# Moving the skew of two DRAM round trips from the load to the store, and loading the value rows in two halves

**Trace summary.** How to read it: one execution, slowest core, us unless ns; L and a number is a source line. 1 busy time by engine, 2 the same in 40 slices (tenths; PEclk the granted TensorE clock), 3 DMA queues, 4 the chain that set the end, 5 groups by cost and what they waited for, 6 DMA issues and landing times. The chain is left out here.

```text
span 1507.3 us, 67693 instructions
## 1 busy us (share of the span) xinstructions
PE 1327.1 (88%) x29626; PEld 913.8 (61%) x29626; DVE 1029.2 (68%) x2081; ACT 794.5 (53%) x1408; POOL 799.7 (53%) x1000
## 2 busy tenths in 40 slices
PE   2685599889999989988999999999999999999987
PEld 1352256666666666666678666766666666666656
DVE  7684478678778877878744566676666666767752
ACT  1342246556556656655631455665665565656544
POOL 3453535344444444445643366666666566666723
PEclk9898569999999999999965599999999799999979
DMA  4544566566666656665554467667666565776541
GB/s 98 139 142 140 176 197 204 177 191 189 188 184 192 189 179 185 190 192 178 182 174 127 129 186 198 184 193 196 188 197 190 161 189 150 199 203 184 147 105 58
DMA packets 167037, 258.84 MB, mean 172 GB/s; under 512 B 33965, under 2 KB 89382, under 8 KB 166743
## 3 DMA queue, kind: packets, MB, share of 16 engines
q1 hardware_dynamic: 155270, 247.68, 54.5%
q0 software_dynamic: 11472, 6.83, 3.5%
HBM read 144.35 MB, written 112.37 MB: 170 GB/s over the span
## 5 line engine op out<-in xcount | busy, mean ns | idle before, releaser
L1412 DVE TRANSPOSE_TENSOR_REDUCE tops<-PS 128x16 f32<-128x512 f32 x1024 | 706.5, 707 | 269.9 <-PE PS L715 248.1
L1102 ACT ACTIVATE PT<-PS 128x512 f32<-128x512 f32 x1024 | 585.9, 596 | 408.9 <-PE PS L715 404.5
L715 PE MATMUL PS<-Qs,Ks 73*32 73x512 bf16 (+29 forms) x11904 | 676.4, 327 | 69.1 <-issue 22.4
L715 PEld LDWEIGHTS PS<-Qs,Ks 73*32 73x32 bf16 (+1 forms) x11904 | 304.8, 99 | 260.2 <-ACT PT L1102 61.7
L715 PE MATMUL PS<-PT,Vst 128*9 128x256 f32 (+7 forms) x7552 | 338.6, 291 | 10.7 <-issue 10.1
L715 PE MATMUL PS<-WT,eye 96*32 96x96 bf16 (+2 forms) x4352 | 286.0, 209 | 4.6 <-issue 4.3
L634 POOL COPY WP<-PT 128x768 f32<-128x768 f32 x128 | 112.6, 879 | 279.0 <-ACT PT L1102 182.9
L715 PEld LDWEIGHTS PS<-PT,Vst 128*9 128x9 f32 x7552 | 187.1, 93 | 80.8 <-issue 17.9
L715 PEld LDWEIGHTS PS<-WT,eye 96*32 96x32 bf16 x4352 | 179.2, 101 | 32.0 <-issue 7.8
L669 POOL TENSOR_TENSOR dq_s<-dq_s,ajp 128x508 f32<-128x508 f32 x128 | 144.9, 1152 | 0.0
L675 POOL TENSOR_TENSOR ajp<-dq_s,ajp 128x1016 bf16<-128x1016 f32 x64 | 138.5, 2164 | 5.2
(11 more groups left out here) (200 smaller groups left out, 1162.0 us busy)
## 6 DMA issues: line engine op xcount, KB each, us to landing
aj_d<-ajp SPq DMA_DIRECT2D x64, 768.0 KB
WT<-aj_d SPq DMA_DIRECT2D x192, 256.0 KB, 4.2
dq_d<-dq_e SPq DMA_DIRECT2D x64, 512.0 KB
dq_s<-dq_d SPq DMA_DIRECT2D x64, 512.0 KB
TOE<-toe_d SPq DMA_DIRECT2D x32, 768.0 KB, 6.7
q_stack<-PT SPq DMA_DIRECT2D x24, 256.0 KB, 2.5
Qs<-q_stack SPq DMA_DIRECT2D x64, 96.0 KB
Ks<-k_stack SPq DMA_DIRECT2D x64, 96.0 KB
```

Of the source, the lines that this page charges most:

```text
L715: return pe.matmul(o, l, r, start=start, stop=stop, skip_group_check=True)
L1102: act.activation(PT[:, TILE + N * J + 512 * half:TILE + N * J + 512 * half + 512], PS[:, 2 + u % 2, :], ACT.Exp).then_inc(s2_read, 1)
L1412: dve.tensor_reduce(tops[:, (h + 1) % 2, 16 * (s % 2):16 * (s % 2) + 16, s // 2], PS[:, s % 2, :].rearrange("p (c i) -> p c i", i=TILE), A ...
```

**Old kernel.**

| | before |
|---|---|
| runs, median (lowest to highest) | 1511.12 us (1493.65 to 1514.05) |
| the profiled execution | 1509.16 us, span 1507.3 us |
| TensorE matmul (PE) busy | 1327.1 us, 88% of the span |
| VectorE (DVE) busy | 1029.2 us, 68% |
| GpSimd (POOL) busy | 799.7 us, 53% |
| ScalarE (ACT) busy | 794.5 us, 53% |
| DMA, main hardware queue | 247.68 MB, 54.5% of 16 engines |

**Reference program.**

```python
q, k, v = (qkv[0] * scale, qkv[1], qkv[2])            # (B, H, N, hd), N = 1024, hd = 8
attn = jnp.einsum('bhid,bhjd->bhij', q, k)
rp = clip(j - i, -31, 31) + 31                        # 63 buckets by distance
qL = jnp.einsum('bhid,hdm->bhim', q, rpe_k_table)
attn = attn + jnp.take_along_axis(qL, idx, axis=-1)
kL = jnp.einsum('bhjd,hdm->bhjm', k * scale, rpe_q_table)
attn = attn + jnp.swapaxes(jnp.take_along_axis(kL, idx, axis=-1), 2, 3)
attn = softmax(attn)
out = jnp.einsum('bhij,bhjd->bhid', attn, v)
S = segment_sum of attn by bucket, for each i
out = out + jnp.einsum('inbh,hnd->bhid', S, rpe_v_table)
```

**Change tried.** The row pitch with the skew moves from the load to the store for `dq_d` and for `aj_d`: the store writes rows one element further apart than they are read, and the load then reads rows at a plain pitch. The load of `WT` also leaves out the last 32 columns of each row, which no product reads. The value rows for a pair of heads are loaded as two halves, one in each body of the pair before, in place of one load in the first body of the pair itself; the first pair and the pair after the experts (`hm` = 30) get both halves at their own time.

```diff
@@ -118,7 +118,7 @@
         tab_stack = dram("tab_stack", [H * HD, COMBOS, 2, P], BF16)
         dq_d = dram("dq_d", [P, DROW])
         toe_d = dram("toe_d", [H, REACH, HD])
-        aj_d = dram("aj_d", [2, 3, P, N], BF16)
+        aj_d = dram("aj_d", [2, 3, P * (N + 1) + 64], BF16)
         xn_d = dram("xn_d", [T, C + E])
         acc_d = dram("acc_d", [T + P, C])
         yb_d = dram("yb_d", [E * CAP, C])
@@ -419,8 +419,8 @@
                          dq_e[0:edge // 8, :].rearrange("p (h x) -> p h x", h=H)).then_inc(toe_out, 16)
             sp.dma_start(toe_d[:, edge:edge + DIST, :].rearrange("h m d -> m h d"),
                          Ym[0:DIST, 0:C].rearrange("p (h d) -> p h d", h=H)).then_inc(toe_out, 16)
-            sp.dma_start(dq_d[:, 0:64], Z[:, 0:64]).then_inc(zeros_out, 16)
-            sp.dma_start(dq_d[:, 64 + N:DROW], Z[:, 0:DROW - 64 - N]).then_inc(zeros_out, 16)
+            sp.dma_start(dq_d[:, 0:P], Z[:, 0:P]).then_inc(zeros_out, 16)
+            sp.dma_start(dq_d[:, N:DROW], Z[:, 0:DROW - N]).then_inc(zeros_out, 16)
             sp.dma_start(zero_d, Z[0:3, 0:N // 2].bitcast(BF16)).then_inc(zeros_out, 16)
 
             def stores(g, p, k2):
@@ -463,9 +463,18 @@
             def load_results(n):
                 sp.dma_start(Y[:, 8 * n:8 * n + 8, :], yb_d[n * 1024:(n + 1) * 1024, :].rearrange("(a p) c -> p a c", p=P)).then_inc(y_in[n], 16)
 
+            APITCH = P * (N + 1) + 64
+
             def shear(p, part):
 
-                return rows(aj_d, (3 * p + part) * P * N + TILE - 1, [[N - 1, TILE], [TILE * N, 4], [1, N]])
+                return rows(aj_d, (3 * p + part) * APITCH + TILE, [[N, TILE], [TILE * (N + 1), 4], [1, N - TILE]])
+
+            def value_rows(h, part):
+
+                n = SPAN * HD // 2
+                own = toe_d[bass.ds(place(h)[1], 1), 0:SPAN, :].rearrange("a v d -> a (v d)")
+                sp.dma_start(TOE[:, h // 2 % 2, :, :].rearrange("p a b -> p (a b)")[:, n * part:n * part + n],
+                             rows(own, own.offset + n * part, [[HD, P], [1, n]])).then_inc(toe_in, 16)
 
             def iteration(i, c, peeled):
                 h = 4 * i + c
@@ -485,13 +494,15 @@
                     sp.wait_ge(aj_out, 16 * (t + 1))
                     wait(sp, s2_ready, SLOTS * h)
                     for part in range(3):
-                        sp.dma_start(WTb[TILE * part:TILE * part + TILE, t % 3, :, :, :].rearrange("p s j n -> p s (j n)"),
+                        sp.dma_start(WTb[TILE * part:TILE * part + TILE, t % 3, :, :, :].rearrange("p s j n -> p s (j n)")[:, :, 0:N - TILE],
                                      shear(t % 2, part)).then_inc(wt_in[t % 3], 16)
-                if on(0) and fresh(h):
-                    wait(sp, y_psum, h - 2)
-                    own = toe_d[bass.ds(place(h)[1], 1), 0:SPAN, :].rearrange("a v d -> a (v d)")
-                    sp.dma_start(TOE[:, h // 2 % 2, :, :].rearrange("p a b -> p (a b)"),
-                                 rows(own, own.offset, [[HD, P], [1, SPAN * HD]])).then_inc(toe_in, 16)
+                if h in (0, hm):
+                    value_rows(h, 0)
+                    value_rows(h, 1)
+                if 0 <= h and h + 2 - h % 2 < HEADS and h + 2 - h % 2 != hm:
+                    n = h + 2 - h % 2
+                    wait(sp, y_psum, n - 2)
+                    value_rows(n, h % 2)
                 if h - hm in (3, 9, 15):
                     load_results((h - hm + 3) // 6)
                 if 0 <= h < (T + P) // (2 * (C + E)):
@@ -512,16 +523,17 @@
                 if on(4):
                     sp.wait_ge(dq_copied, h + 5)
                     wait(sp, dq_in, 16 * (h + 4))
-                    sp.dma_start(dq_d[:, 64:64 + N], dq_e[:, :]).then_inc(dq_out, 16)
+                    sp.dma_start(rows(dq_d, P - 1, [[DROW - 1, P], [1, N]]), dq_e[:, :]).then_inc(dq_out, 16)
                     sp.wait_ge(dq_out, 16 * (h + 5))
                     wait(sp, aj_parts, h + 3)
-                    sp.dma_start(dq_s[:, h % 2, :], rows(dq_d, 1, [[DROW + 1, P], [1, N]])).then_inc(dq_in, 16)
+                    sp.dma_start(dq_s[:, h % 2, :], dq_d[:, 64:64 + N]).then_inc(dq_in, 16)
                 if on(3):
                     t = h + 3
                     sp.wait_ge(aj_parts, t + 1)
                     if t > 1:
                         sp.wait_ge(wt_in[(t - 2) % 3], 48 * ((t - 2) // 3 + 1))
-                    sp.dma_start(aj_d[t % 2].rearrange("n p x -> p n x"), ajp[:, t % 2, :, :, :].rearrange("p n j d -> p n (j d)")).then_inc(aj_out, 16)
+                    sp.dma_start(rows(aj_d, 3 * (t % 2) * APITCH + 1, [[N + 1, P], [APITCH, 3], [1, N]]),
+                                 ajp[:, t % 2, :, :, :].rearrange("p n j d -> p n (j d)")).then_inc(aj_out, 16)
                 if h in (13, 16):
 
                     sp.wait_ge(rows_out, 16 * (G + 3))
@@ -963,7 +975,7 @@
                     if s == 13 and on(-1):
 
                         misc_free(h, (top_read, h + 1), (on_ready, h - 1), (aj_copied, h + 4, 2), (dq_copied, h + 5))
-                        pe.wait_ge(toe_in, 16 * sum(fresh(k) for k in range(h)))
+                        pe.wait_ge(toe_in, 32 * sum(fresh(k) for k in range(h)))
                         for part in range(2):
                             pe.wait_ge(win_in[part], h)
                         near(h - 1)
```

**Forecast.** TensorE, busy 331 of 360 us, was taken to bound the kernel, paying waits in its order in full. 1511 + 104 (late maxima in 29 even bodies) - 15 (lighter collision) = 1600 us, range 1535 to 1660.

**Effect.** New time over old: 1.1796, so slower.

| | before | after |
|---|---|---|
| median (lowest to highest) | 1512.59 us (1493.65 to 1520.98), 4 runs | 1783.44 us (1763.74 to 1792.72), 4 runs |
| ratio to before, 95% interval | | 1.1796 (1.1612 to 1.1981) |
| span of the profiled execution | 1507.3 us | 1783.1 us |
| TensorE matmul busy | 1327.1 us | 1481.9 us, the same 29,626 matmuls |
| span less TensorE busy | 180.2 us | 301.2 us |

The kernel became 18% slower. Of the 276 us by which the span grew, 121 us are time in which TensorE had no matmul at work, and 155 us are the same matmuls taking longer.

A forecast was written before the change was run, and what follows sets the result against it.

The forecast's parts named there:

- The clock: TensorE's clock: a higher one, given back for the idle time, could halve the loss; no term in the sum.
- The dq store moves from 399.95 to about 406.0 us: SyncE, one even body: the store waits for the relative-value products, which TensorE finished only at 405.55 us.
- The dq load lands by the transposes or a little late: Same even body: load issued 4.8 us behind the store, at 410.8, landing by the transposes of 413.34 or little late.
- 1 us of slack off, 3.6 us for each even body: Maxima rows 4.6 us late, less 1 us slack, leaves 3.6 us in each of 29 even bodies: 104 us.
- The skews cost 1 us per head or less, either way: Odd stride moved from load to store: 1 us per head or less, either way.
- The lighter collision gives back 15 us: Value rows and dq store collide less: about 0.5 us a pair given back, 15 us.
- The other side: Second score pass runs enough ahead to absorb late maxima, aligned loads cut queue time: 1,490 us; chance of faster 0.07.

**Why the direction was right and the size wrong.**

**Main cause.** The prediction said that SyncE's wait for the relative-value products, ahead of the dq store, would make the store, the load and the maxima late, and that TensorE would pay for it. That was right. With that wait alone added to the kernel before, and no transfer changed, the time went from 1490.27 to 1645.82 us (ratio 1.1048). With the block that holds the wait and the half load moved behind the dq and band transfers in the changed kernel, and all transfers kept, the ratio fell from 1.1796 to 1.0426. The place of this block in SyncE's program is therefore 13.7 of the 18.0 points, and its wait alone makes 10.5. The span grew by 276 us: TensorE had no work for 121 us more, and the same 29,626 matmuls took 155 us more at a lower clock.

**The clock: put at nothing in the sum, the step that failed by most.** The sum had no term for the clock, and the prediction held that a higher one might be given back for the idle time. The opposite happened. After a wait of 3.46 us (up to 505.27 us) TensorE ran at a granted clock of 0.50 for 3 us, and, behind a second wait of 1.58 us, at 0.50 for another 10 us, 512 to 522 us, with work all the time. Each of the 28 waits for a late dq load is followed by such a stretch, within 2 us of its end. In all, the same matmuls took 1481.9 in place of 1327.1 us: 155 us, more than the 121 us of added idle time. Busy time times mean clock stays almost the same, 1327.1 x 0.911 = 1209 us before, 1481.9 x 0.807 = 1196 us after and 1402.2 x 0.862 = 1209 us with the wait alone, so the products did not become more costly in any other way. Cut into slices of 2 us from 840 to 1440 us, the granted clock was under 0.6 in 10% of the slices before, in 27% with the wait alone and in 43% after the change. The Trainium skill, TensorE: Matmul & The Clock Gate, section "HAM oscillation — how this bites in real kernels", describes a kernel whose waits for DMA between groups of matmuls send the array back to half clock again and again; the trace here agrees, with 0.50 behind a wait of 3.46 us.

That the standing still is what lowers the clock was tested by filling it: with 534 extra products put into the waits of the changed kernel its mean clock rose from 0.807 to 0.856, the share of slices under 0.6 fell from 43% to 33%, the other products became 64 us shorter, and the time was 1763.16 us, no longer than without the extra 131 us of work. This shows the cause for 64 of the 155 us. For the rest it is argued from the traces, as waits were left over in that run.

**"The dq store moves from 399.95 to about 406.0 us": right.** That is 6.1 us late. In the changed kernel's 28 bodies with a late store it comes 7.5 us (median; 7.1 to 10.5) behind the start of the products for dq, against 1.7 us in most bodies of before: 5.8 us late. The load then comes 5.0 us behind the store, where the forecast had 4.8, and the maxima 5.1 us behind the load, where it had 5.3.

**"The dq load lands by the transposes or a little late": this step failed.** From the load's issue at 410.8 us to the transposes at 413.34 the prediction left 2.5 us. In the 28 bodies TensorE's wait ends 4.3 us (median; 4.0 to 5.6) behind the issue. The body that the forecast was read from also has its transposes late, 15.1 us behind the start of the products for dq; in the second half of the changed kernel most wait from 13.1 us on. Together TensorE waited 96.5 us for that load in 29 waits (105.0 less the 8.5 us at the start), 3.3 us each.

**"1 us of slack off, 3.6 us for each even body": mis-sized.** The prediction took only the maxima's lateness, because they come last. In the trace both waits are paid, one behind the other: 3.3 us for the load and (81.8 - 16.0) / 29 = 2.3 us for the maxima, 5.6 us together, 162 us in all. Other idle time of TensorE became 41 us shorter, so the idle time grew by 121 us, not far from the 104 us of the forecast. That nearness is partly luck, as the load's wait was not in the sum, and some of the 121 us belongs to the skewed stores.

**"The skews cost 1 us per head or less, either way": right as a bound, but the sum had nothing for it.** With both skews in the stores, and the value rows loaded as before, the kernel took 1545.06 us against 1490.27 us, 55 us or 0.86 us per head. With only the skew of the fp32 dq rows in the store it took 1505.09 us against 1505.59 us. By subtraction the cost lies with the bf16 band, whose rows are stored 2,050 bytes apart and loaded as 1,984 in place of 2,048 bytes; the band was not run by itself. The page shows the main hardware queue busy 54.5% of 1507.3 us (821 us) before and 56.0% of 1544.2 us (865 us) with both skews in the stores, for 1.5 MB less. First before, then with both skews:

```profile
q1 hardware_dynamic: 155270, 247.68, 54.5%
```

```profile
q1 hardware_dynamic: 155270, 246.17, 56.0%
```

Whether the odd store or the shorter rows of the load make these 43 us stays open, and so does how much of the 55 us they are.

**"The lighter collision gives back 15 us": not seen.** With the halves loaded at the end of the body the kernel took 1555.35 us, with one whole load 1545.06 us, both with the skews in the stores: the halves cost about 10 us. Half loads between the wait and the dq store made things worse, not lighter: 1673.1 us with them (one run), 1645.82 us with the wait alone.

**The other side** that the prediction named, 1,490 us by absorbed maxima and a shorter queue, failed on both counts: the maxima were not absorbed (81.8 us of waits), and the main queue's time grew from 821 to 879 us (49.3% of 1783.1 us).

**What to carry to other kernels.**

On an engine that issues transfers in program order, a wait is paid by everything behind it: before a load is moved earlier, look up what the semaphore guards (here a buffer that the same body still reads) and what stands behind it, and put it at the end of the body if those are needed sooner. Where TensorE bounds a kernel, do not price new idle time at its own length alone: with the one wait added to the kernel before, 61 us more idle time came with 75 us of longer matmuls, 2.2 times the idle time together. How far this factor holds elsewhere is not shown. Look at every wait in the chain: here two that queue behind each other were both paid. And ask of every transfer how long it takes from its issue until the data can be used, not only when it is issued.

**What the runs showed of the hardware.**

- A wait of 3.46 us was followed by 3 us at a granted clock of 0.50 and, after a second wait of 1.58 us, by 10 us more at 0.50 with TensorE at work throughout; products whose result nobody reads, put into such waits, raised the run's mean clock from 0.807 to 0.856 and were free in time (1763.16 against 1783.44 us).
- Writing fp32 rows of 4 KB to DRAM with a pitch 4 bytes under that of the load, and reading them at a plain pitch, took as long as a plain store with the load's pitch 4 bytes over the store's: 1505.09 against 1505.59 us. With the bf16 rows of the band stored 2 bytes further apart as well, and loads of 1,984 bytes, the kernel was slower by 3.4%.
